# A recurrence between attention and experts: the output product split into three f32r products, with its statistics and expert selection rewritten

## The edit

Wo and y are each split into a high f32r part (written by ScalarE) and a low part, the rest (made by VectorE), and y Wo is three f32r products (high high, high low, low high) with the twelve matmuls spread three to a step. The mean and the variance of y move from VectorE's bn_stats to ScalarE passes with sums. The ranks by comparing all pairs of experts become the hardware's eight sorted values and their indices. The power for y moves from behind the third step's start to behind the fourth's. The last tile's residual and statistics come a round earlier, the counts' product follows the last prefix in another bank, constants of the plan are made in a draining round. The high halves of expert 0's weights are made in the scan by ScalarE (rounds 7, 9, 11); the experts' start is reordered on VectorE. To make room, buffers of the recurrence lie in the experts' w_high, which is now allocated with the experts' w_low.

```diff
+    HIGH_AT = [ex.SLOTS + 4 + 2 * part for part in range(ex.PARTS)]
...
-        WoT = sb("WoT", [P, C, D])
+        WoH, WoL = sb("WoH", [P, C, D], F32R), sb("WoL", [P, C, D], F32R)
+        yH, yL = (sb(n, [P, C, P], F32R) for n in ("yH", "yL"))
...
-                    if st == 2 and has(k - 1):
+                    if st == 3 and has(k - 1):
                         power2(k - 1, 1 - s)
...
-            def wo_chunk(j, s, c):
...
-                last = pe.matmul(Wb[s][:], yT[s][:, c].rearrange("p t b -> p (t b)"), WoT[:, c, :], start=(c == 0), stop=(c == C - 1))
...
+            def wo_product(j, s, first_op, n):
+
+                for i in range(first_op, first_op + n):
+                    low_y, c = i // (2 * C), i % C
+                    if i == 0:
...
+                        pe.wait_ge(yH_ready, j + 1)
+                    if i == 2 * C:
+                        pe.wait_ge(yL_ready, j + 1)
+                    last = pe.matmul(Wb[s][:], (yL if low_y else yH)[:, c, :], (WoL if i // C == 1 else WoH)[:, c, :],
+                                     start=(i == 0), stop=(i == 3 * C - 1))
...
+                if j == TILES - 1:
+                    pe.matmul(Bo[:, 0:P], ones[:], oh[:, None, :].to_broadcast([P, P // E, E]), start=True, stop=False)
+                    pe.matmul(Bo[:, 0:P], ones[:], rt.acc[:, None, :].to_broadcast([P, P // E, E]),
+                              start=False, stop=True).then_inc(cnt_full, 1)
...
-                        for c in ((), (0,), (1,), (2, 3))[st] if k1(k) else (st,):
-                            wo_chunk(k - 1, 1 - s, c)
                         if st == 0:
                             turn_y(k - 1, 1 - s)
+                        first_op, n_ops = ((0, 0), (0, 2), (2, 4), (6, 6))[st] if k1(k) else (3 * st, 3)
+                        wo_product(k - 1, 1 - s, first_op, n_ops)
...
+            def take_y(j, s):
+
+                act.wait_ge(yT_ready, ST * (j + 1))
+                if has(j - 1):
+                    act.wait_ge(wo_done, j)
+                act.copy(yH[:], yT[s].rearrange("p c t b -> p c (t b)")).then_inc(yH_ready, 1)
+
+            def stats2(j):
+
+                act.wait_ge(y_full, j + 1)
+                if has(j - 1):
+                    act.wait_ge(rs2_ready, j)
+                act.activation(passed, Yb[:], ACT.Identity, accum_out=y_sum[:]).then_inc(y_sum_step, 1)
...
+                act.activation(y_nmean[:], y_sum[:], ACT.Copy, scale=-1.0 / D).then_inc(y_sum_step, 1)
...
+                act.activation(passed, Yb[:], ACT.Square, bias=y_nmean[:, 0:1], accum_out=y_sq[:]).then_inc(st2_done, 1)
+                act.wait_ge(st2_done, j + 1)
+                act.activation(ve2[:], y_sq[:], ACT.Identity, scale=1.0 / D, bias=eps[:, 0:1]).then_inc(ln2_ready, 1)
...
                     take_router()
                 if has(k - 3):
                     take_xn3(k - 3)
+                if scan:
+                    take_y(k, n % 2)
                 if scan and has(k - 3):
                     exp(k - 3)
...
                     load_uc(act, k + 2, n % 2)
+                if scan:
+                    stats2(k)
+                if k in HIGH_AT:
...
+                    ex.first_high(act, HIGH_AT.index(k))
...
+            def low_y(j, s):
+
+                dve.wait_ge(yH_ready, j + 1)
+                if has(j - 1):
+                    dve.wait_ge(wo_done, j)
+                dve.tensor_tensor(yL[:], yT[s].rearrange("p c t b -> p c (t b)"), yH[:].bitcast(F32), ALU.subtract).then_inc(yL_ready, 1)
...
+            def top_experts(j):
...
+                dve.max(highest[:], ew).then_inc(top_step, 1)
+                dve.wait_ge(top_step, n + 1)
+                dve.max_index(rt.top[:, idx(dve, j), :], highest[:], ew).then_inc(top_step, 1)
+
+            def one_hot(j):
...
+                dve.tensor_tensor(oh2[:], rt.expert_no[:, None, :].to_broadcast([P, 2, E]),
+                                  top[:, :, None].to_broadcast([P, 2, E]), ALU.is_equal).then_inc(top_step, 1)
+                dve.wait_ge(top_step, n + 3)
+                dve.tensor_tensor(oh[:], oh2[:, 0, :], oh2[:, 1, :], ALU.add).then_inc(top_step, 1)
...
-                if has(k - 2):
+                if has(k - 2) and k != TILES + 1:
                     residual(k - 2, s)
                 if scan and has(k - 4):
-                    compare_experts(k - 4)
+                    top_experts(k - 4)
...
                 if has(k - 1):
-                    stats2(k - 1)
+                    low_y(k - 1, 1 - s)
                 if scan and has(k - 4):
-                    rank_experts(k - 4)
+                    one_hot(k - 4)
...
+                if k == TILES:
+                    residual(k - 1, 1 - s)
+                    stats3(k - 1)
                 if has(k - 4):
                     row_places(k, n, loads)
+                if k == TILES:
+                    plan_constants()
...
+            low_first(0, GATE)
+            low_first(0, UP)
+            low_x(0, 0)
+            low_first(0, DOWN)
             stored_counts()
             rank_weights()
```

More of the change, by code:

```diff
@@ L7 @@
 F32R = mybir.dt.float32r
+U32 = mybir.dt.uint32
+TOP = 8
 BF16 = mybir.dt.bfloat16
 I32 = mybir.dt.int32
-U32 = mybir.dt.uint32
 ALU = mybir.AluOpType
@@ L774, with __init__ @@
 class RecurrenceWeights:
-    def __init__(self, nc, sh, Wr, Wo, decay, ln_w, ln_b, bo, gate_w, stack):
+    def __init__(self, nc, sh, ex, Wr, Wo, decay, ln_w, ln_b, bo, gate_w, stack):
         def sb(name, shape):
             return stack.enter_context(nc.sbuf_tensor(name, shape, F32))
-        self.Wr, self.Wo = (sb(n, [P, sh.C, sh.D]) for n in ("wr_rows", "wo_rows"))
-        self.ln_w, self.ln_b, self.bo = (sb(n, [P, sh.D]) for n in ("lnw_b", "lnb_b", "bo_b"))
-        self.gate_w = sb("gw", [sh.E, sh.D])
+        self.Wr, self.Wo = ex.room(0, 0), ex.room(0, 1)
+        self.ln_w, self.ln_b, *perm = ex.rows(0, 2)
+        self.bo = sb("bo_b", [P, sh.D])
+        self.gate_w = ex.rows(1, 2)[2][0:sh.E]
         self.decay = sb("dec_h", [P, P])
@@ L790, in __init__ @@
                             decay[c * P:(c + 1) * P].rearrange("(o d) -> o d", o=1).to_broadcast([sh.B, P])) for c in range(sh.C)]
-        self.WrT = sb("WrT", [P, sh.C, sh.D])
-        self.w_perm = [sb(f"w_perm{i}", [P, sh.C, P]) for i in range(2)]
-        self.w_scaled = sb("w_scaled", [P, sh.D])
+        self.WrT = ex.room(1, 0)
+        self.w_perm = [rows.rearrange("p (q e) -> p q e", q=sh.C) for rows in perm]
+        self.w_scaled = ex.rows(1, 2)[3]
         self.w_sum, self.w_nmean, self.bo_col = (sb(n, [P, sh.C]) for n in ("w_sum", "w_nmean", "bo_col"))
@@ L797, in __init__ @@
         self.loaded = stack.enter_context(nc.semaphore("recurrence_w_in"))
-        self.u, self.c = ([sb(f"g_{n}{s}", [P, sh.D]) for s in range(2)] for n in "uc")
+        rows = ex.rows(1, 1)
+        self.u, self.c = rows[0:2], rows[2:4]
         self.uc_out = [stack.enter_context(nc.semaphore(f"uc_out{s}")) for s in range(2)]
@@ L842, in load, with recurrence_gates @@
             eng.dma_start(dst, src).then_inc(done, 16)
-def recurrence_gates(nc, sh, ident, x1, x1_last, bg, br, decay, u_d, c_d, rw, rt, ahead):
+def recurrence_gates(nc, sh, ident, x1, x1_last, bg, br, decay, u_d, c_d, rw, rt, ex, ahead):
     D, C, N = sh.D, sh.C, sh.N
@@ L856, in recurrence_gates @@
         wgH, wgL = sb("wgH", [P, C, D], F32R), sb("wgL", [P, C, D], F32R)
[L857 to L860, removed]
+        bg_b, br_b, om_b, dec_b = ex.rows(2, 0)
         xt = rt.x2
-        xn = [sb(f"g_xn{s}", [P, D]) for s in range(2)]
+        xn, zt = ex.rows(2, 1)[0:2], ex.rows(2, 1)[2:4]
+        xm = ex.rows(2, 2)
         xnH = [sb(f"g_xnH{s}", [P, C, P], F32R) for s in range(2)]
         xnL = [sb(f"g_xnL{s}", [P, C, P], F32R) for s in range(2)]
-        zt = [sb(f"zt{s}", [P, D]) for s in range(2)]
-        z = [sb(f"z{s}", [P, D]) for s in range(2)]
-        xm = [sb(f"xm{s}", [P, D]) for s in range(4)]
+        z = ex.rows(1, 2)[0:2]
         u, cc = rw.u, rw.c
@@ L1200, in __init__ @@
         self.ew = sb("ew", [P, tiles, E])
-        self.rank = sb("rank", [P, tiles, E])
+        self.top = sb("top", [P, tiles, TOP], U32)
         self.places = sb("places", [P, tiles, 2])
-        self.second = sb("second", [P, 2])
+        self.expert_no = sb("expert_no", [P, E])
         self.acc = sb("acc", [P, E], BF16)
@@ L1216, in recurrence @@
     TILES, ST = sh.N // P, P // B
-    TOP_OPS = 7
+    TOP_OPS = 4
     PLACE_OPS = 4
     LAG, RING = 5, 4
+    HIGH_AT = [ex.SLOTS + 4 + 2 * part for part in range(ex.PARTS)]
     with ExitStack() as stack:
@@ L1235, in recurrence @@
         df_h = sb("df_h", [P, P])
-        zero = sb("zero", [P, D])
+        zero, xn3T = ex.rows(1, 2)[0:2]
+        xn3_early, y_rows = ex.rows(2, 0)[0:2], ex.rows(2, 0)[2:4]
+        xn3T = xn3T.rearrange("p (c i) -> p c i", c=C)
         tri = sb("tri", [P, P], BF16)
@@ L1240, in recurrence @@
         mhalf = sb("r_mhalf", [P, 1])
```

(138 more changed lines are left out.)

18 lines of the change are left out of this document (3 added, 15 removed).

## The computation

```python
def _L0_attn_ref(x, decay, Wr, br, Wg, bg, Wo, bo, ln_w, ln_b):
    decay_factor = jax.nn.sigmoid(decay)
    one_minus = 1.0 - decay_factor
    z = jax.nn.sigmoid(jnp.einsum('bld,ed->ble', x, Wg) + bg)
    def step(h, inp):
        x_t, z_t = inp
        pred_x = h @ Wr.T + br
        error = x_t - pred_x
        h_new = decay_factor * h + one_minus * (z_t * error)
        return (h_new, h_new)
    _, ys = jax.lax.scan(step, h0, (x_t_first, z_t_first))
    y = jnp.moveaxis(ys, 0, 1)
    mean = jnp.mean(y, axis=-1, keepdims=True)
    var = jnp.mean(jnp.square(y - mean), axis=-1, keepdims=True)
    y = (y - mean) * jax.lax.rsqrt(var + EPS) * ln_w + ln_b
    return jnp.einsum('bld,ed->ble', y, Wo) + bo
...
    router_logits = hidden @ gate_w.T
    routing_weights = jax.nn.softmax(router_logits.astype(jnp.float32), axis=-1)
    topk_weights, topk_indices = jax.lax.top_k(routing_weights, top_k)
...
x = x + _L0_attn_ref(_layernorm(x, axis=-1), ...)
x = x + _L0_ffn_ref(_layernorm(x, axis=-1), ...)
```

## Baseline

| what | us |
|---|---|
| median of the timed runs | 1303.7 |
| the profiled execution's own time | 1306.38 |
| its span in the trace | 1304.6 |
| first and last prediction of the scan start / its last state is transposed | 729.8 / 890.15 / 892.4 |
| draining rounds and places, until the counts' product starts | 892.4 to 910.90 |
| VectorE's plan after the counts | 911.33 to 917.5 |
| first row load of the experts is issued / lands | 919.28 / 922.0 |
| first / second expert tile's first product starts | 924.72 / 934.23 |
| 760 to 891 us, of 131: TensorE, VectorE, GpSimd, ScalarE busy | 127.6, 108.8, 102.4, 20.5 |
| granted TensorE clock in 760 to 891 / 891 to 911 / 911 to 934 | 1.00 / 0.76 / 0.62 |
| DMA in 760 to 891 | share 0.71, 233 GB/s |
| GpSimd, mean of one: gd, g, half of the added bias, scatter of rows, a power | 0.46, 0.48, 0.73, 1.06, 0.56 |

### Its profile

The page is one execution under the profiler, slowest core; times in us unless marked ns, Lnnn a source line. Parts: engine busy times, 40 slices in busy tenths (PEclk is TensorE's granted clock), DMA queues, the critical chain, the costliest instruction groups (busy, mean ns, idle before and its releaser), DMA issues. The chain is left out here.

```text
span 1304.6 us, 29552 instructions
## 1 busy us (share of the span) xinstructions
PE 1211.7 (93%) x10419; PEld 729.8 (56%) x10420; DVE 733.0 (56%) x1569; ACT 412.1 (32%) x894; POOL 589.0 (45%) x642
## 2 busy tenths in 40 slices
PE   2899999999999999999989699997699999999993
PEld 1344444444444444444367466564588888888882
DVE  5555566755556665555489678787632323233235
ACT  3443445543445544344156111112221111112110
POOL 1113333222333322333069568787386564530972
PEclk9899999999999999999989799998799999999997
DMA  9644566444566544456075679752133444412556
GB/s 328 241 163 166 211 217 217 146 166 158 182 217 217 190 146 167 161 206 211 10 235 146 217 253 310 236 173 108 46 96 122 148 161 145 161 55 68 156 162 187
DMA packets 95187, 225.22 MB, mean 173 GB/s; under 512 B 10089, under 2 KB 26601, under 8 KB 91025
## 3 DMA queue, kind: packets, MB, share of 16 engines
q1 hardware_dynamic: 78912, 181.05, 40.4%
q0 software_dynamic: 10288, 33.57, 7.7%
q10 hardware_dynamic: 5920, 9.72, 2.3%
HBM read 178.95 MB, written 45.35 MB: 172 GB/s over the span
## 5 line engine op out<-in xcount | busy, mean ns | idle before, releaser
L322 POOL TENSOR_TENSOR wb<-wb,w 128x512 f32<-128x512 f32 x120 | 149.3, 1275 | 338.0 <-ACT wb L508 338.0
L392 PE MATMUL S<-ctxT,x 32*64 32x416 f32 (+1 forms) x4096 | 184.3, 508 | 13.6 <-DVE ctxT L648 13.6
L392 PEld LDWEIGHTS S<-ctxT,x 32*64 32x64 f32 x4096 | 109.5, 132 | 89.8 <-issue 43.3
L630 DVE STREAM_TRANSPOSE ctxT<-ctx_one 128x1024 f32<-128x1024 f32 (+1 forms) x128 | 115.1, 946 | 21.3 <-DMA ctx_one<-in_ctx_dram 21.0
L427 PE MATMUL O<-ctx_one,probsT 128*64 128x512 f32 (+1 forms) x448 | 110.9, 611 | 0.0
L522 ACT ACTIVATE x<-S,w2R,w3R 128x128 f32<-128x128 f32 x256 | 93.4, 490 | 19.2 <-PE S L383 19.2
L1987 POOL TENSOR_TENSOR w_low<-w_low,w_high 128x2048 fp32r<-128x2048 f32 x21 | 96.8, 4608 | 1.7
L2172 DVE TENSOR_TENSOR f_hL<-f_TH,f_hH 128x512 fp32r<-128x512 f32 x39 | 27.0, 692 | 120.4 <-ACT f_hH L2125 120.4
L2130 ACT ACTIVATE sg<-f_G 128x512 f32<-128x512 f32 x39 | 23.3, 597 | 193.1 <-PE f_G L2072 193.1
L508 ACT ACTIVATE wb<-w,hcb 128x512 f32<-128x512 f32 x120 | 77.5, 746 | 0.0
L1516 PE MATMUL Pb<-WrT,yT 128*32 128x128 f32 x2016 | 70.4, 282 | 6.5 <-DVE yT L1763 6.1
(11 more groups left out here) (291 smaller groups left out, 2435.8 us busy)
## 6 DMA issues: line engine op xcount, KB each, us to landing
ctx_one<-in_ctx_dram SPq DMA_DIRECT2D x64, 512.0 KB, 4.4
x<-in_ctx_dram SPq DMA_DIRECT2D x16, 1536.0 KB, 9.3
ctx_two<-in_ctx_dram SPq DMA_DIRECT2D x16, 1536.0 KB, 9.4
ctx_one<-in_ctx_dram SPq DMA_DIRECT2D x64, 256.0 KB, 5.0
w_low<-_L_ffn_gate_up_proj_dram POOLq DMA_DIRECT2D x10, 1024.0 KB, 8.0
f_xt<-routed_x SPq DMA_DIRECT2D x39, 256.0 KB, 2.7
routed_y<-f_yt SPq DMA_DIRECT2D x39, 256.0 KB, 2.1
w_low<-_L_ffn_gate_up_proj_dram SPq DMA_DIRECT2D x6, 1024.0 KB, 11.9
```

The lines of the kernel that those rows point to most:

```text
L322: pool.tensor_tensor(wb[:, slot, b], wb[:, slot, b], w0[:, c], ALU.add).then_inc(wb_ready, 1)
L392: last = pe.matmul(S[64 * b:64 * b + 64, a, 0:tiles * Q], qr[a * Q:(a + 1) * Q, k, 64 * b:64 * b + 64], ctxT[a * Q:(a + 1) * Q, 0:tiles, b ...
L630: return dve.transpose(ctxT[:, pos:pos + n, b], src[:, i:i + n, :].rearrange("p t (k r) -> p t k r", r=Q))
```

## Measured

Change in run time: -0.28%.

The changed kernel takes 1302.96 us (median of 14 runs, 1297.38 to 1305.05) where the kernel before took 1305.86 us beside it (14 runs, 1301.7 to 1308.2). The ratio is 0.9972, with a 95% interval of 0.996 to 0.9985: faster by 3 us, not by the forecast 15 us. The profiled executions' spans say the same, 1304.6 and 1301.6 us.

What follows compares the result with a forecast made beforehand. The prediction took TensorE to bound the scan, with the step's loop and GpSimd as next limits. Shorter rounds, first rounds, drain and experts' start summed as 11 - 2 + 4.5 + 1.5 = 15 us, giving 1289 us, range 1281 to 1299.

Steps and rivals of the forecast that it cites:

- 11 us for shorter rounds: In the scan: rounds of 9.4 us, 0.8 us less over some 14 rounds, 11 us gained.
- 2 for the first rounds: In the scan's first rounds: the extra low halves of Wo and their waits cost 2 us.
- 4.5 for the drain: Behind the scan: earlier last residual 2.5 us, shorter selection 0.7, count beside the prefix 1.0, early plan constants 0.4.
- 1.5 for the experts' start: In the expert stage: the second tile no longer waits for the weights, 1.5 us gained.
- the forecast 9.4: In the scan: the expected length of a round of four steps in us, 0.8 us less than before.
- Twelve f32r products take 2.7 us instead of 3.9, and TensorE's round falls by 1.2 us to 9.0.: TensorE in the scan: single-pass products every 0.22 to 0.23 us replace four f32 chunks of 0.97 us a round.
- GpSimd is the next wall, by its own time of 9.2 us, and moving the power evens that out.: GpSimd in the scan: operations of 8.7 us a round, about 9.2 with gaps; moving the power evens out but removes nothing.
- its unlikely way to end slower: In the scan: longer ScalarE chain and late loads on saturated GpSimd add 0.7 us a round, about 1308 us; slower 0.07.
- Behind the scan everything is serial: Between scan and experts: savings there count in full and add up to 4.5 us.
- ScalarE can take its new work: ScalarE in the scan: mostly idle, it can take 2.5 us of copy and statistics.

## Looking back

### Why the prediction was wrong

The direction was right, and the forecast of 1289 us was wrong in its size: 15 us were expected and 2.9 us came. The sum was 11 us for shorter rounds, minus 2 for the first rounds, plus 4.5 for the drain, plus 1.5 for the experts' start.

**The main cause is in the rounds of four steps.** The scan was to lose 9 us and lost 2.9. Where no transfer was late, in rounds 11 to 14, a round fell by 0.35 us, from 10.06 to 9.71, and not to the forecast 9.4: a VectorE operation in the step's loop was stretched by GpSimd, at a cost of 0.4 us a round. Late transfers hid another 1.9 us of the scan. Two steps of the reasoning on the rounds failed.

- "Twelve f32r products take 2.7 us instead of 3.9, and TensorE's round falls by 1.2 us to 9.0." The price of 0.22 us was read from a run of such products back to back in the expert stage. Here they stand in threes between f32 operations, and the first of each three takes 0.33 us: 0.80 us a step, 3.2 a round, a saving of about 0.7 us and not 1.2. Two variants in which TensorE is busy all the time give its own round: 9.91 us with one f32 product, 9.29 us with three f32r products and GpSimd's addition of the output bias to x left out. So the products save TensorE 0.62 us, and its round falls from 10.06 to 9.29, by 0.77.
- "GpSimd is the next wall, by its own time of 9.2 us, and moving the power evens that out." The wall was VectorE and GpSimd holding each other up, not GpSimd's time. H, the new state, stands in the step's loop and reads two tiles of SBUF; it took 0.64 to 0.74 us instead of 0.29 when GpSimd's addition of the bias to x had started shortly before it. With TensorE's low products left out altogether the round stayed at 9.68 us; with a power of a single column in the place of the bias addition, which takes 0.55 us instead of 0.73 and touches hardly any SBUF, H was 0.29 us and the round 9.29. So 0.4 us a round were lost there, and 4.2 us of the scan (153.9 to 149.7 us without the addition). The Trainium skill states this in "SBUF — State Buffer", section "Who interferes with whom": a VectorE instruction with two SBUF inputs contends with a GpSimd instruction that reads SBUF, and whichever started first keeps the other waiting. The trace agrees, with these numbers. Before the change H came later beside the addition, when it was nearly over, and took 0.29 us in rounds 11 to 14. Whether the addition at another place of the round would spare H was not tried, nor whether the moved power helped to bring the two together.

With the weight loads moved and the bias addition left out, the scan of the changed kernel takes 149.7 us against 158.7 for the kernel before with its loads moved: 9.0 us, just the forecast. That is partly luck. TensorE's saving was taken 0.4 us a round too large, and about as much was then taken off for a limit by GpSimd's own time, which the variants do not show.

**Transfers hid a part of it.** Rounds 7 to 10 took 44.0 us before and 43.8 after, and with six of nine weight loads moved behind the last load of x 40.25 and 38.8: x came late behind the weights in both kernels, and faster rounds only waited longer. The prediction had this wait as its unlikely way to end slower, not as a limit on the gain. In the scan the two kernels stand 4.8 us apart with the loads moved and 2.9 us with the loads in place. Moving them is no cure as it was done: in both kernels 3.4 us are lost again between the scan and the experts.

**The drain gave nothing of the 4.5 us.** From the last state to the experts' first product it took 32.7 us before and 33.1 after. "Behind the scan everything is serial" added up savings of VectorE's chain, and it did get shorter: its plan of the expert tiles ends 3.7 us earlier, 2.5 us of which is the scan's earlier end. But the experts begin at a fixed distance behind the last scatter of rows to them: from its issue to VectorE's first operation of the experts it took 5.95 to 5.99 us in seven of the eight traces, of both kernels and six variants (6.27 us in the one without the bias addition), whether the plan had ended 0.9 us before that or 2.4. In the changed kernel no engine was at work in the last 2.35 us of it; the scatters' median from issue to landing is 2.7 us, and what fills the rest is not shown. And the last scatter did not come earlier against the scan's end, 20.6 us behind it after and 20.3 before: the earlier residual now stands in front of the places of an earlier tile, and the last tile's normalised rows wait 1.81 us for an older scatter to free their buffer. All this is read from the traces; neither cause was taken away alone, and a kernel with a slower plan was not tried.

**The small terms.** The first rounds were to cost 2 us: round 1 took 1.2 us longer, waiting for the low halves of Wo, and round 0 0.6 less. The second expert tile's first product comes 1.05 us sooner after the first's (1.5 forecast), of which 0.9 us is kept to the end. That ScalarE can take its new work held but for one round: in round 12, where the 1.9 us copy of weights met a slow issue on its queue, TensorE waited 0.30 us for it, and the round took 9.81 us. With the loads moved and the bias addition left out, the three rounds with such copies took 9.29, 9.29 and 9.28 us.

### What to carry to other kernels

Before taking work from the engine that bounds a loop, look for stretched instructions on the others: compare the shortest and the longest execution of the same operation, and see what ran beside the long one. Here the next limit was made of these, not of busy times added up. And see which transfers keep a pace of their own: a faster loop in front of them only waits longer.

### What the runs showed of the hardware

- An f32r product of 128x512 starts the next one after 0.22 to 0.24 us in a row of its kind, but the first one behind an f32 operation holds TensorE for 0.33 to 0.35 us; one f32 product of the same shape holds it 0.97 us (granted clock 1.00).
- H, a 128x128 operation on two tiles of SBUF, takes 0.29 us alone and up to 0.74 us when GpSimd has begun an addition of 128x256 before it; in the rows shown it then ends 0.14 to 0.15 us behind the addition. In the other direction GpSimd's decay of the state (gd, also 128x128 on two tiles) went from 0.46 to 0.58 us behind the low half of y on VectorE, to 0.64 at most in the changed kernel and to 0.69 in the variant with powers.
- After 2.26 us without work TensorE's granted clock was 0.57 over the next 4 us in round 7, and thirty-two small matmuls took 1.94 us instead of 1.08.
